# Token selection of an audio-tower kernel rebuilt: token layout, gate in the one-hot, bias MLP, inverse square root, and the order of the work

## The chip, the cores and the metric

The kernel runs on all 8 cores of one Trainium2 chip. Each core takes 4 of the 32 batch elements and shares nothing with the others. The metric is the device time of the slowest core in microseconds (us), the median of several runs. Engines are named as in the profile: PE (TensorE), PEld (its weight loads), DVE (VectorE), ACT (ScalarE), POOL (GpSimd), SP (SyncE, which here only issues DMAs).

## What is computed

For each element, x is 375 tokens of 64 features. A score per token is its dot product with a vector; the best 187 tokens are kept, in order of score, and each is multiplied by the sigmoid of its score. Attention with 8 heads of 8 features follows, with cosine similarity and a bias from a small MLP over log distances, then a mixture of 8 experts of which 2 are taken:

```python
scores = einsum('bnf,fo->bn', inputs, score_proj); top_idx = top_k(scores, k)[1]
h = take(inputs, top_idx) * sigmoid(take(scores, top_idx))
h = h + attn(layernorm(h)):  q, k, v = heads(x @ qkv_w.T + qkv_b)
    attn = (q / |q|) @ (k / |k|).T * exp(min(logit_scale, log 100)) + bias
    bias = relu(rel @ mlp1_w.T + mlp1_b) @ mlp2_w.T + mlp2_b     # rel: signed log distance
    out = softmax(attn) @ v @ proj_w.T + proj_b
h = h + ffn(layernorm(h)):   2 of 8 gelu experts, weighted by softmax of their logits
```

## The kernel before, in words

There is one program for each engine, written out by hand; an engine does its instructions in that order, and waits on semaphores where it needs another engine's result. So the order of the work is the order of the five lists: SP from line 259, POOL from 314, ACT from 387 (its list of stages from 516), DVE from 609 (its list of stages from 885), PE from 1040 (its list from 1245). The 4 elements are handled in groups `GROUPS = ((0, 1), (1, 1), (2, 2))`: element 0, element 1, and elements 2 and 3 together. Where two elements share a buffer in PSUM the later one waits until the earlier one is read out.

**Selection.** `X` (L131) holds the 375 tokens of an element as 125 partitions x 3 columns x 65 numbers, the 65th being the score. SP loads each element (L262) in runs of 64 numbers. POOL multiplies by the score vector (L332), DVE sums (`sum_score`, L622), PE spreads the scores along a row (`scores_row`, L1043), and DVE counts for each token how many come before it (`rank_column`, L626, three columns) and makes a one-hot matrix (`place_column`, L635, three columns). PE gathers the tokens with it (`gather`, L1053) into `MA`, ACT copies them to `sel` and takes the exponential of the score (L407, L410), and DVE makes the sigmoid and multiplies (`gate_step`, L640).

**Normalisation.** `moments` (L656), `ln_step` (L680) and `normalise` (L689) normalise the kept tokens. PE transposes them (`transpose_tokens`, L1066), ACT copies (`normed_tokens`, L412), PE makes queries, keys and values (`queries_keys_values`, L1076), ACT squares and copies them (L422, L423), DVE finds the lengths (`len_step`, L695) and scales the heads (`scale_heads`, L719). The inverse square root (`rsqrt`, L665) takes `RSQRT = 11` dependent small instructions: two for the first guess and three Newton rounds of three.

**Attention.** The scaled heads go into `stack` in two half-precision parts (ACT `high_parts` L425, `repeated_parts` L432, POOL `low_parts` L349), PE transposes them (`transpose_heads`, L1087), ACT copies the queries (`transposed`, L439) and DVE the keys (`transposed_keys`, L729). Then for 8 half tiles PE makes the logits and DVE their row maxima (`row_max` L1102, `split_max` L738); the maxima go into the queries (`queries_less_max`, L1119 and ACT L443), PE makes the logits a second time (`logits`, L1130), ACT exponentiates (`exps`, L448), PE weighs the values (`weigh`, L1150), and the output passes through PE, ACT and DVE back into the tokens (`attention_out` L457, `outputs_back` L1165, `divide` L747, `normed_outputs` L1173, `normed_out` L464, `project` L1180, `add_attention` L757).

**Bias.** PE multiplies the distances by the first MLP layer (L1254), ACT applies the relu (L400), PE the second layer (L1263), ACT scales (L521), DVE splits into two parts (L910, L914). SP writes the result to DRAM and reads it back with a shift of one per row (L280 to L294).

**Other.** POOL clears `stack`, `V` and `kT` (L338 to L343) after the products. `keep_awake(n)` (L1239) issues n multiplications of an identity that nobody reads. The expert part (L763 to L872, L1187 to L1237) normalises with the same `rsqrt` (`norm_step`, L772), in chunks of elements 0 and 1, 2, and 3.

Of the kernel before, what the change touches and what calls it, by code (L numbers as in the profile page):

```python
# [13 lines left out]
B_ALL, N, C = 32, 375, 64  # L14
# [8 lines left out]
TP, TC = 125, 3  # L23
REL = LQ + NSEL - 1
# [12 lines left out]
RSQRT = 11  # L37
POOL_TILES = 6
NORMED = 1 + RSQRT
LENGTHS = 3 + RSQRT  # L40
# [9 lines left out]
def gated(g):  # L50

    return sum(3 + 2 * kept(k) for k in range(g))
# [29 lines left out]
def audio_tower(nc, x, score_proj, qkv_w, qkv_b, proj_w, proj_b, logit_scale, mlp1_w, mlp1_b,  # L82
# [8 lines left out]
    with ctx:  # L91
# [6 lines left out]
        def sem(name):  # L98
# [14 lines left out]
        qk_scale = sb("qk_scale", [HALF, 2, H])  # L113
# [3 lines left out]
        rel = sb("rel", [2, 2 * REL])  # L117
        m1t = sb("m1t", [2, META])
        m1b = sb("m1b", [META, 1])
        m2t = sb("m2t", [META, H])  # L120
# [10 lines left out]
        X = sb("X", [TP, B, TC, C + 1])  # L131
# [5 lines left out]
        sel = sb("sel", [HALF, 2 * B, C + 1])  # L137
        egate = sb("egate", [HALF, 2 * B])
        gate = sb("gate", [HALF, 2 * B])
# [3 lines left out]
        ln_i = sb("ln_i", [HALF, 2 * B], i32)  # L143
# [7 lines left out]
        len_i = sb("len_i", [HALF, B, 4 * H], i32)  # L151
        len_y = sb("len_y", [HALF, B, 4 * H])
# [36 lines left out]
        n_i = sb("n_i", [HALF, MAXTILES], i32)  # L189
# [40 lines left out]
        qkv_at = (s2[:, 0:512], s2[:, 512:1024], MA, MA)  # L230
# [4 lines left out]
        names = """c_wscore c_qkvw c_qkvb c_projw c_projb c_ls c_rel c_m1t c_m1b c_m2 c_moe c_moe2 const_pool const_dve  # L235
            const_act const_pe experts_ready q_stored k_stored q_loaded k_loaded products score ranks_row rank_done
            onehot_done gathered sel_out qT1_out gate_steps ln_steps xn_done xnT_ready xnT_out qkv_ready qkv_out len_steps
# [5 lines left out]
        (c_wscore, c_qkvw, c_qkvb, c_projw, c_projb, c_ls, c_rel, c_m1t, c_m1b, c_m2, c_moe, c_moe2, const_pool, const_dve,  # L243
         const_act, const_pe, experts_ready, q_stored, k_stored, q_loaded, k_loaded, products, score, ranks_row, rank_done,
         onehot_done, gathered, sel_out, qT1_out, gate_steps, ln_steps, xn_done, xnT_ready, xnT_out, qkv_ready, qkv_out, len_steps,
# [7 lines left out]
        x_v = x.rearrange("b (p c) f -> b p c f", c=TC)  # L253
# [5 lines left out]
        def _(sp):  # L259
            sp.dma_start(wscore[:, :], score_proj.rearrange("f o -> o f").broadcast_to([TP, C])).then_inc(c_wscore, 16)  # L260
            for b in range(B):
                sp.dma_start(X[:, b, :, 0:C], x_v[b, :, :, :]).then_inc(x_loaded[b], 16)  # L262
# [7 lines left out]
            sp.dma_start(w1raw[0:C, :, :], W1.rearrange("e d h -> d e h")).then_inc(c_moe, 16)  # L270
            sp.dma_start(w1raw[C:2 * C, :, :], W1.rearrange("e d h -> d e h")).then_inc(c_moe, 16)
            sp.dma_start(wr_raw[0:C, :], Wr).then_inc(c_moe, 16)
            sp.dma_start(wr_raw[C:2 * C, :], Wr).then_inc(c_moe, 16)
            for row in range(2):
                sp.dma_start(b2raw[row:row + 1, :], b2.rearrange("(o e) d -> o (e d)", o=1)).then_inc(c_moe, 16)


            sp.wait_ge(const_dve, 1)
            sp.wait_ge(const_act, 5)
            sp.dma_start(bias_dram[2, :, :], dist16[:, 2, :]).then_inc(q_stored, 16)  # L280
            sp.wait_ge(const_dve, 4)
# [11 lines left out]
            for part in range(2):  # L293
                sp.dma_start(bias_k[:, part, :, :], sheared(part, 0, WK)).then_inc(k_loaded, 16)  # L294
            sp.dma_start(w2[:, :, :], W2.rearrange("e h d -> h e d")).then_inc(c_moe2, 16)
# [18 lines left out]
        def _(pool):  # L314
# [12 lines left out]

            pool.wait_ge(c_wscore, 16)
            for b in range(B):

                pool.wait_ge(x_loaded[b], 16)
                nc.gpsimd.tensor_tensor(prod[:, b, :, :], X[:, b, :, 0:C],  # L332
                                        wscore[:, :].rearrange("p (o f) -> p o f", o=1).broadcast_to([TP, TC, C]),
                                        ALU.mult).then_inc(products, 1)

            nc.gpsimd.memset(stack[:, :, :, :, :, :].bitcast(f32), 0.0).then_inc(const_pool, 1)  # L338
            nc.gpsimd.memset(V[:, :, :, :, :], 0.0).then_inc(const_pool, 1)
            pool.wait_ge(const_pool, 10)  # L340
            nc.gpsimd.memset(stack[:, :, :, 1, :, 24:25].rearrange("p b t h o -> p (b t) (h o)"), 1.0).then_inc(const_pool, 1)
            nc.gpsimd.memset(V[0:HALF, :, :, :, D:D + 1].rearrange("p b t h o -> p (b t) (h o)"), 1.0).then_inc(const_pool, 1)
            nc.gpsimd.memset(kT[:, :, :, :, :].bitcast(f32), 0.0).then_inc(const_pool, 1)  # L343
            nc.gpsimd.memset(flip16[:, :].bitcast(f32), 0.0).then_inc(const_pool, 1)
            pool.wait_ge(const_pool, 14)
            nc.gpsimd.affine_select(out=flip16[:, :], in_=flip16[:, :], compare_op=ALU.not_equal, fill=1.0,
                                    base=1 - HALF, pattern=[[1, HALF]], channel_multiplier=1).then_inc(const_pool, 1)
# [39 lines left out]
        def _(act):  # L387
# [158 lines left out]
            for u in range(3):  # L546
                exps(0, u)
# [61 lines left out]
        def _(dve):  # L609
# [119 lines left out]
            def transposed_keys(b, hh):  # L729
# [3 lines left out]
                if hh == 0:  # L733
                    dve.wait_ge(const_pool, PADS)
# [733 lines left out]
```

## Time and profile before

| | us |
|---|---|
| median of 3 runs (lowest, highest) | 122.49 (122.33, 122.77) |
| the profiled execution | 122.41 |
| its span, on its slowest core (core 5) | 120.7 |
| spans of the 8 cores | 116.7 to 120.7 |

The profiled execution's time is 1.7 us more than the span of its slowest core, which is the stretch between the first and the last instruction that the profiler saw. Rows give start, length, engine, line and operation, output and inputs with their shapes, and, in brackets, how long the engine sat idle before and what ended that.

### The profile page before, as it was taken

The numbers are of one execution on the slowest core, as the hardware profiler recorded it, in microseconds if no ns is written. First come the engines' busy times: TensorE is split into PE (matmuls) and PEld (weight loads), VectorE is DVE, ScalarE is ACT, GpSimd is POOL, SyncE is SP. The second block draws the span as 40 slices with busy tenths as digits, with TensorE's granted clock in tenths as the row PEclk, the third lists the DMA queues.
The fourth block names the chain that finished last, engine by engine and source line by source line (L and its number), as shares of the span: only waits on it lengthen the run. The fifth ranks groups of instructions, "written<-read, shape, count | busy, mean of one in ns | idle before, by whom it ended". The sixth has DMA issues, their size and how long they took to land. (4 is left out here: it accounts for less than half of the span.)

```text
span 120.7 us, 2467 instructions; the slowest of 8 cores (116.7 to 120.7 us)
## 1 busy us (share of the span) xinstructions
PE 98.7 (82%) x843; PEld 70.6 (59%) x843; DVE 94.6 (78%) x370; ACT 50.1 (41%) x133; POOL 31.1 (26%) x66
## 2 busy tenths in 40 slices
PE   2809508999997759797889988999899999999960
PEld 2714106289985425575527834785487588788850
DVE  6018999899099797968597387578988899999993
ACT  4001101131305750484516921654377966637330
POOL 7226991000004000030000394000000003757830
PEclk9999999999999995999999999999999999999999
DMA  0232610000799000000000000000000000000000
GB/s 4 28 76 57 156 22 0 0 5 9 144 191 179 21 0 5 3 3 0 0 0 5 0 0 0 0 5 0 0 0 5 3 0 5 8 11 8 16 14 16
DMA packets 8900, 3.01 MB, mean 25 GB/s; under 512 B 5523, under 2 KB 8884, under 8 KB 8888
## 3 DMA queue, kind: packets, MB, share of 16 engines
q1 hardware_dynamic: 7778, 2.84, 11.6%
q10 hardware_dynamic: 1110, 0.01, 0.5%
q8 instruction: 7, 0.11, 0.4%
q14 instruction: 5, 0.04, 0.1%
HBM read 2.64 MB, written 0.21 MB: 24 GB/s over the span
## 5 line engine op out<-in xcount | busy, mean ns | idle before, releaser
L743 DVE TENSOR_REDUCE stack<-s 94x2 f16<-94x374 f32 x32 | 17.0, 545 | 4.1 <-PE s L1116 3.7
L453 ACT ACTIVATE P<-s 94x376 f32<-94x376 f32 (+1 forms) x32 | 15.2, 479 | 6.9 <-PE s L1145 6.7
L379 POOL TENSOR_TENSOR yw<-yw 94x256 f32<-94x256 f32 (+2 forms) x18 | 9.1, 503 | 30.8 <-DVE yw L854 29.8
L1141 PE MATMUL s<-bias_k,flip 96*94 96x376 f16 (+1 forms) x64 | 15.8, 328 | 1.2 <-ACT qT L446 0.7
L353 POOL TENSOR_TENSOR stack<-qn,stack 94x128 f16<-94x128 f32 x8 | 3.2, 424 | 47.0 <-ACT stack L428 47.0
L1243 PE MATMUL s<-ident 128*128 128x128 f16 (+1 forms) x114 | 12.7, 288 | 2.3 <-POOL ident L320 2.3
L1114 PE MATMUL s<-bias_q,flip 96*94 96x374 f16 x32 | 11.4, 357 | 3.8 <-DVE stack L743 2.2
L1243 PEld LDWEIGHTS s<-ident 128*128 128x128 f16 (+1 forms) x114 | 11.6, 150 | 2.6 <-POOL ident L320 2.3
L500 ACT ACTIVATE hT<-s,b1c 128x188 f32<-128x188 f32 x32 | 11.3, 421 | 3.0 <-PE s L1209 2.9
L1116 PE MATMUL s<-kT,qT 128*94 128x374 f16 x32 | 10.9, 341 | 0.0
L1061 PE MATMUL MA<-X,onehot 125*94 125x65 f32 x48 | 6.7, 310 | 5.1 <-DVE onehot L637 5.1
L1061 PEld LDWEIGHTS MA<-X,onehot 125*94 125x94 f32 x48 | 6.1, 221 | 7.6 <-DVE onehot L637 6.4
L1145 PE MATMUL s<-qT,kT 128*94 128x188 f16 (+1 forms) x64 | 10.4, 243 | 0.0
L1232 PE MATMUL s<-w,hT 128*94 128x64 f32 x96 | 10.0, 249 | 0.0
L1114 PEld LDWEIGHTS s<-bias_q,flip 96*94 96x94 f16 x32 | 3.9, 122 | 10.4 <-DVE stack L743 7.2
L1232 PEld LDWEIGHTS s<-w,hT 128*94 128x94 f32 x96 | 8.8, 162 | 1.4 <-issue 1.1
L637 DVE TENSOR_SCALAR onehot<-place,rank 125x188 f32<-125x188 f32 x12 | 9.4, 825 | 0.0
L1145 PEld LDWEIGHTS s<-qT,kT 128*94 128x94 f16 (+1 forms) x64 | 7.8, 122 | 2.4
L1141 PEld LDWEIGHTS s<-bias_k,flip 96*94 96x94 f16 (+1 forms) x64 | 6.2, 122 | 4.2 <-ACT qT L446 1.5
L736 DVE COPY kT<-s 32x376 f16<-32x376 f16 x16 | 5.6, 349 | 3.8 <-ACT qT L441 3.4
L1160 PE MATMUL MB<-P,V 93*32 93x188 f32 (+1 forms) x128 | 7.8, 332 | 0.0
L1209 PE MATMUL s<-xsT,w1s 128*128 128x188 f16 x64 | 7.8, 245 | 0.0
(176 smaller groups left out, 188.1 us busy)
## 6 DMA issues: line engine op xcount, KB each, us to landing
bias_k<-bias_scratch SPq DMA_DIRECT2D x2, 423.0 KB, 8.6
w1raw<-in_L_ffn_W_dram SPq DMA_DIRECT2D x2, 256.0 KB
bias_q<-bias_scratch SPq DMA_DIRECT2D x1, 421.5 KB, 5.8
X<-in_x_dram SPq DMA_DIRECT2D x4, 93.8 KB
w<-in_L_ffn_W_dram SPq DMA_DIRECT2D x1, 256.0 KB
out_dram<-yo SPq DMA_DIRECT2D x4, 23.5 KB
out_dram<-yo SPq DMA_DIRECT2D x4, 23.2 KB
w_raw<-in_L_attn_qkv_w_dram SPq DMA_DIRECT2D x2, 24.0 KB, 2.4
```

Source lines behind the costliest of these rows:

```text
L379: nc.gpsimd.tensor_tensor(yw[:, m, 0:half, :], yw[:, m, 0:half, :], yw[:, m, half:2 * half, :], ALU.add).then_inc(y_sum, 1)
L453: nc.scalar.activation(P[0:rows, pair, 2 * k:2 * k + 2, :].rearrange("p j l -> p (j l)"), s2[0:rows, 512 * k:512 * k + 2 * LQ], ACT.Exp, s ...
L500: nc.scalar.activation(hT[:, e, 2 * b:2 * b + 2, :].rearrange("p t l -> p (t l)"), layer1[n % 4][:, 0:LQ], ACT.Gelu, bias=b1c[:, e:e + 1], ...
L637: nc.vector.tensor_scalar(onehot[:, b, c, :], place[:, :], rank[:, b, c:c + 1], None, ALU.is_equal).then_inc(onehot_done, 1)
L743: nc.vector.tensor_reduce(stack[:, b, half, 0, 2 * j:2 * j + 2, 24:25], s1[0:HALF, 512 * (n % 2):512 * (n % 2) + 2 * NSEL].rearrange("p (h ...
L1061: last = mm(MA[0:HALF, at:at + C + 1], onehot[:, b, c, half * HALF:(half + 1) * HALF], X[:, b, c, :], start=c == 0, stop=c == TC - 1)
L1114: mm(o.rearrange("p (h m) -> p h m", h=2), flip16[:, :], bias_q[:, 2 * j:2 * j + 2, shear:shear + NSEL], start=True, stop=False)
L1116: mm(o.rearrange("p (h m) -> p h m", h=2), qT1[:, b, g, half * HALF:(half + 1) * HALF], kT[:, b, g, hh:hh + 2, 0:NSEL], start=False, stop= ...
L1141: mm(s2[0:rows, at:at + 2 * LQ].rearrange("p (h l) -> p h l", h=2), flip16[:, 0:rows], bias_k[:, part, h0:h0 + 2, shear:shear + LQ], start ...
L1145: last = mm(s2[0:rows, at + j * LQ:at + (j + 1) * LQ], kT[:, b, g, 2 * k + j, tile * HALF:tile * HALF + rows], qT2[:, g, :], start=False, ...
L1232: last = mm(o[:, (e - at) * C:(e - at + 1) * C], hT[:, e, m, :], w2[:, e, :], start=False, stop=True, skip_group_check=True)
L1243: mm(s2[:, 1536:1664], operand[:, :], operand[:, :], start=True, stop=True)
```

## The change

The tokens of an element are loaded as runs of 192 numbers into 120 partitions, the last 5 partitions of all four elements by a DMA of their own; the score gets a tile of its own (`sc`). The gate is computed from all 375 scores and multiplied into the one-hot, so that the gathered tokens come out gated, straight into `hsel`. Element 0's product moves from POOL to DVE. The first MLP layer and its relu become one activation of the distances, which are loaded to 96 partitions. The clearing of `stack`, `V` and `kT` moves from POOL to DVE and ACT, at the start. `rsqrt` has 8 steps (a cubic round and a Newton round), and the logit scale goes into the squared length. The bias loads are issued ahead of the expert weights. In ACT's list `hidden` makes the scaled MLP bias, the 96x748 relu and the second layer's weights, `gate_exps` the exponentials of a group's scores (those of group 2 wait for element 3's), `empty_values` clears `V`, and `distances` makes three 8x374 activations. The lists of DVE, ACT and PE are reordered. The diff is cut: arguments are shortened, several calls of a list stand on one line, loops are written short, and of the reordered lists only the new order stands (the old one is in the kernel's lines named above).

```diff
+TQ = 120
-RSQRT = 11
+RSQRT = 8
@@ sync
-            sp.dma_start(wscore[:, :], ...)
-            for b in range(B):
-                sp.dma_start(X[:, b, :, 0:C], x_v[b, :, :, :]).then_inc(x_loaded[b], 16)
+            def tokens_in(b): sp.dma_start(X[0:TQ, b, :, :]..., x_v[b, 0:TQ, :]).then_inc(x_loaded[b], 16)
+            tokens_in(0)
+            sp.dma_start(X[TQ:TP, :, :, :]..., x_v[:, TQ:TP, :]...).then_inc(x_rest, 16)
+            for b in range(1, B):
+                tokens_in(b)
...
@@ gpsimd
-            for b in range(B):
+            for b in range(1, B):
                 nc.gpsimd.tensor_tensor(prod[:, b, :, :], X[:, b, :, :], ...)
-            nc.gpsimd.memset(stack...); memset(V...); memset(kT...)
+            pool.wait_ge(dist_fwd, 2)
+            nc.gpsimd.tensor_tensor(dist16[:, 1, 1:1 + REL], dist, dist16[:, 0, ...], ALU.subtract)
@@ scalar
+            act.dma_start(wscore...); act.dma_start(rel[:, :], rel_log.broadcast_to([META, 1 + 2 * REL]))
+            act.dma_start(m1w...); act.dma_start(m1b...); act.dma_start(m2raw...); act.dma_start(m2b...)
...
+            hidden()
+            gate_exps(0)
+            empty_values() 
+            distances() 
+            gate_exps(1)
             gathered_tokens(0)
...
             normed_tokens(0)
             queries_keys_values(0)
+            gathered_tokens(1)
+            gate_exps(2)
             high_parts(0)
             repeated_parts(0)
+            transposed(0)
+            queries_less_max(0)
+            exps(0, 0)
             normed_tokens(1)
+            exps(0, 1)
             queries_keys_values(1)
+            exps(0, 2)
             gathered_tokens(2)
+            exps(0, 3); exps(0, 4); high_parts(1); repeated_parts(1)
+            exps(0, 5); exps(0, 6); transposed(1); exps(0, 7)
             scaled_weights()
             high_weights()
             queries_less_max(1)
             exps(1, 0)
             attention_out(0)
+            normed_tokens(2); exps(1, 1)
+            queries_keys_values(2); exps(1, 2)
+            queries_keys_values(3)
             exps(1, 3)
             normed_out(0)
             exps(1, 4)
+            high_parts(2); repeated_parts(2); exps(1, 5); exps(1, 6)
             high_parts(3)
             repeated_parts(3)
             exps(1, 7)
+            transposed(2)
             transposed(3)
@@ vector
+            memset kT (4 of 128x752), stack (5 parts), V's ones
...
+            dve.wait_ge(c_rel, 16); dve.wait_ge(c_m1, 32)
+            nc.vector.scalar_tensor_tensor(m1c, m1w[:, 0:1], rel[:, 0:1], m1b, ALU.mult, ALU.add)
+            def product(b): wait c_wscore, x_loaded[b], x_rest; prod = X * wscore
+            def gates_open(g): wait gate_exp; egate + 1; reciprocal
             def place_column(b, c):
-                tensor_scalar(onehot, place, rank[c], None, ALU.is_equal)
+                tensor_scalar(onehot, place, rank[c], gate[c], ALU.is_equal, ALU.mult)
...
+            product(0); sum_score(0); gates_open(0)
+            rank_column(0, 0); rank_column(0, 1); place_column(0, 0)
+            rank_column(0, 2); place_column(0, 1); place_column(0, 2)
             sum_score(1)
+            ls = min(ls, LOG100); gates_open(1); rank_column(1, 0)
             moments(0); ln_step(0, ...); normalise(0)
+            sum_score(2)
+            rank_column(1, 1); place_column(1, 0); rank_column(1, 2)
+            place_column(1, 1); place_column(1, 2)
             len_step(0, ...); scale_heads(0)
+            sum_score(3); rank_column(2, 0..2)
+            transposed_keys(0, 0..3)
             moments(1)
+            gates_open(2)
+            for n in range(8): ln_step(1, n); split_max(0, n)
+            ln_step(1, 8); normalise(1)
+            for c in range(TC): rank_column(3, c); place_column(2, c)
+            for n in range(LENGTHS): len_step(1, n); place_column(3, n) if n < TC
+            scale_heads(1); moments(2)
+            ln_step(2, ...) with transposed_keys(1, 0..3) after step 6
             normalise(2)
+            prio = prio_i
+            split_max(1, 0..7)
+            len_step(2, ...)
             scale_heads(2)
             scale_heads(3)
@@ tensor
+            transpose m2raw; keep_awake(6)
             scores_row(0)
+            for r in (1, 0): mm(s2..., m2t, hid[:, r * REL:(r + 1) * REL])
             gather(0)
+            scores_row(1)
             ...                  # four weight transposes
-            keep_awake(30)
+            keep_awake(20)
             transpose_tokens(0)
-            keep_awake(10)
             queries_keys_values(0)
-            keep_awake(12)
+            scores_row(2); gather(1)
             scores_row(3)
-            keep_awake(26)
+            keep_awake(16)
             transpose_heads(0)
+            keep_awake(6)
             row_max(0, 0..7)
-            keep_awake(12)
+            keep_awake(6)
             queries_less_max(0)
+            logits(0, 0); transpose_tokens(1); logits(0, 1); queries_keys_values(1)
+            logits(0, 2); logits(0, 3); gather(2); gather(3)
+            logits(0, 4); logits(0, 5); logits(0, 6)
             transpose_heads(1)
+            logits(0, 7); row_max(1, 0); row_max(1, 1); weigh(0, 0)
+            row_max(1, 2..4); weigh(0, 1); row_max(1, 5..7)
             queries_less_max(1)
             weigh(0, 2)
             logits(1, 0)
             weigh(0, 3)
+            transpose_tokens(2); logits(1, 1); queries_keys_values(2)
+            logits(1, 2); queries_keys_values(3)
             outputs_back(0)
             logits(1, 3); logits(1, 4)
             normed_outputs(0)
+            logits(1, 5); project(0); logits(1, 6); logits(1, 7)
             transpose_heads(2)
```

## Rows read from the trace of the kernel before

**Rows 1.** The page: busy time of the engines.
```profile
PE 98.7 (82%) x843; PEld 70.6 (59%) x843; DVE 94.6 (78%) x370; ACT 50.1 (41%) x133; POOL 31.1 (26%) x66
```
**Rows 2.** Timeline of core 5, its first 14 us: start, length, engine, line, operation.
```profile
1.15 0.69 DVE L611 MEMSET xnT<- 1x752 f32 x1 [0.19 <-issue]
...
2.25 0.33 ACTq L392 DMA_DIRECT2D m1b<-in_L_attn_mlp_b_dram  x1
...
7.66 0.57 POOL L332 TENSOR_TENSOR prod<-X,wscore 125x192 f32<-125x192 f32 x1 [4.01 <-DMA X<-in_x_dram]
...
8.26 0.35 DVE L624 TENSOR_REDUCE X<-prod 125x3 f32<-125x192 f32 x1 [5.06 <-POOL prod L332]
...
8.76 0.96 PE L1049 MATMUL s<-ident,X 125*125 125x125 f32 x3 [3.14 <-DVE X L624]
...
9.76 0.61 DVE L631 SCALAR_TENSOR_TENSOR flags<-s,X,before 125x375 f16<-125x375 f32 x1
```
**Rows 3.** DMA issues of core 5: tile, queue, size, us from issue to landing.
```profile
m1b<-in_L_attn_mlp_b_dram ACTq DMA_DIRECT2D x1, 0.4 KB, 4.6
```
**Rows 4.** Timeline of core 5, 11 to 30 us.
```profile
11.35 7.00 DVE L637 TENSOR_SCALAR onehot<-place,rank 125x188 f32<-125x188 f32 x3
13.18 1.80 POOL L339 MEMSET V<- 94x2048 f32 x1
...
18.41 2.18 PE L1061 MATMUL MA<-X,onehot 125*94 125x65 f32 x12 [4.79 <-DVE onehot L637]
...
19.92 0.75 DVE L637 TENSOR_SCALAR onehot<-place,rank 125x188 f32<-125x188 f32 x3
...
20.52 1.42 PE L1263 MATMUL s<-hid,m2t 96*8 96x374 f32 x2
...
23.73 0.16 DVE L674 SCALAR_TENSOR_TENSOR ln_t<-ln_y 94x2 f32<-94x2 f32 x1
23.92 0.16 DVE L676 TENSOR_TENSOR ln_t<-ln_t,ln_v 94x2 f32<-94x2 f32 x1
...
27.01 3.27 PE L1243 MATMUL s<-ident 128*128 128x128 f16 x29
```
**Rows 5.** Timeline of core 5, 30 to 42 us.
```profile
32.28 0.83 PE L1243 MATMUL s<-ident 128*128 128x128 f16 x12
...
36.20 0.42 DVE L723 TENSOR_TENSOR qn<-qkv,qk_factor 94x256 f32<-94x256 f32 x1
...
39.97 1.49 DVE L736 COPY kT<-s 32x376 f16<-32x376 f16 x4 [0.62 <-ACT qT L441]
...
40.83 0.33 PE L1114 MATMUL s<-bias_q,flip 96*94 96x374 f16 x1 [0.22 <-DVE kT L736]
```
**Rows 6.** The page: row maxima (DVE) and exponentials (ACT), count, busy us, mean ns.
```profile
L743 DVE TENSOR_REDUCE stack<-s 94x2 f16<-94x374 f32 x32 | 17.0, 545 | 4.1 <-PE s L1116 3.7
L453 ACT ACTIVATE P<-s 94x376 f32<-94x376 f32 (+1 forms) x32 | 15.2, 479 | 6.9 <-PE s L1145 6.7
```
**Rows 7.** Timeline of core 5, 59 to 70 us.
```profile
59.58 0.67 DVE L701 TENSOR_REDUCE len_v<-sq 94x64 f32<-94x512 f32 x1
...
62.59 0.22 DVE L676 TENSOR_TENSOR len_t<-len_t,len_v 94x64 f32<-94x64 f32 x1
...
62.84 0.22 DVE L678 SCALAR_TENSOR_TENSOR len_y<-len_t,len_y 94x64 f32<-94x64 f32 x1
...
68.47 1.49 DVE L736 COPY kT<-s 32x376 f16<-32x376 f16 x4 [1.76 <-ACT qT L441]
```
**Rows 8.** Core 5 by stretches: busy us (x instructions) by engine, granted PE clock, DMA.
```profile
46.00:48.00 2.00, 1.98 (x13) 1.24 (x12) 1.60 (x5) 0.00 (x0) 0.00 (x0) 0.50 0.03 8
```
**Rows 9.** Core 0 by stretches, the same columns.
```profile
50.00:52.00 2.00, 2.00 (x12) 1.56 (x11) 0.54 (x3) 1.48 (x5) 0.78 (x3) 0.50 0.01 4
```
**Rows 10.** Timeline of core 0: its first row maximum and element 2's keys.
```profile
38.39 0.33 PE L1114 MATMUL s<-bias_q,flip 96*94 96x374 f16 x1 [0.22 <-DVE kT L736]
...
67.73 1.49 DVE L736 COPY kT<-s 32x376 f16<-32x376 f16 x4 [1.74 <-ACT qT L441]
```

More of the change, by code:

```diff
@@ L50, in gated @@
 def gated(g):
-    return sum(3 + 2 * kept(k) for k in range(g))
+    return sum(2 * kept(k) for k in range(g))
 def chunk_tiles(c):
@@ L394, in _ @@
-            act.dma_start(m2b[:, :], mlp2_b.rearrange("(n o) -> n o", o=1)).then_inc(c_m2, 16)
-            act.wait_ge(c_m1b, 16)
-            for r in range(2):
-                act.wait_ge(const_pe, r + 1)
-                nc.scalar.activation(hid[:, r * REL:(r + 1) * REL], s2[0:META, 512 * r:512 * r + REL], ACT.Relu,
-                                     bias=m1b[:, :]).then_inc(const_act, 1)
+            act.dma_start(wscore[:, :], score_proj.rearrange("f o -> o f").broadcast_to([TP, C])).then_inc(c_wscore, 16)
@@ new lines, in _, with hidden @@
+            one = ident[C:C + 1, C:C + 1]
+            nc.scalar.activation(xnT[C:C + 1, :, :].rearrange("p b l -> p (b l)"), one.broadcast_to([1, B * LQ]), ACT.Copy)
+            nc.scalar.activation(onT[C:C + 1, :], one.broadcast_to([1, LQ]), ACT.Copy).then_inc(ones_done, 1)
+            def hidden():
+                act.wait_ge(c_m2, 32)
+                nc.scalar.activation(m2bs[:, :], m2b[:, :], ACT.Copy, scale=KSCALE).then_inc(m2t_done, 1)
+                act.wait_ge(c_rel, 16)
+                act.wait_ge(m1c_done, 1)
+                nc.scalar.activation(hid[:, :], rel[:, 1:1 + 2 * REL], ACT.Relu, bias=m1c[:, :],
+                                     scale=m1w[:, 1:2]).then_inc(hid_done, 1)
+                act.wait_ge(m2_turned, 1)
+                nc.scalar.activation(m2t[:, :], MB[0:META, 0:H], ACT.Copy).then_inc(m2t_done, 1)
@@ L514, in high_weights @@
                 nc.scalar.activation(b2hl[:, 0, :], b2raw[:, :], ACT.Copy).then_inc(experts_ready, 1)
-            gathered_tokens(0)
-            act.wait_ge(const_dve, 2)
-            for r in range(2):
-                act.wait_ge(const_pe, 3 + r)
-                nc.scalar.activation(dist[:, :] if r == 0 else dist16[:, 2, 1:1 + REL],
-                                     s2[0:H, 1024 + 512 * r:1024 + 512 * r + REL], ACT.Identity,
-                                     bias=m2bs[:, :], scale=KSCALE).then_inc(const_act, 1)
@@ L541, in _ @@
             gathered_tokens(2)
+            exps(0, 3)
+            exps(0, 4)
+            high_parts(1)
+            repeated_parts(1)
+            exps(0, 5)
+            exps(0, 6)
+            transposed(1)
+            exps(0, 7)
             scaled_weights()
             high_weights()
-            queries_less_max(0)
-            for u in range(3):
-                exps(0, u)
-            high_parts(1)
-            exps(0, 3)
-            repeated_parts(1)
-            exps(0, 4)
-            transposed(1)
@@ L656, in moments @@
+                dve.wait_ge(gate_done, 2 * g + 2)
+                nc.vector.tensor_scalar(onehot[:, b, c, :], place[:, :], rank[:, b, c:c + 1], gate[:, b, c:c + 1],
+                                        ALU.is_equal, ALU.mult).then_inc(onehot_done, 1)
             def moments(g):
-                k, t0, n = gated(g) + 3, 2 * GROUPS[g][0], kept(g)
-                held(dve, gate_steps, k, spare)
+                k, t0, n = gated(g), 2 * GROUPS[g][0], kept(g)
+                held(dve, sel_out, g + 1, spare)
@@ L978, in _ @@
                 if n >= 4:
-                    for i in range(3 * (n - 4), 3 * (n - 3)):
+                    for i in range(3 * (n - 4), min(3 * (n - 3), NORMED)):
                         norm_step(0, i)
```

459 lines of the change are left out of this document (239 added, 220 removed).

## The prediction, made before the result was seen

> **What bounds the kernel now.** I read the page first: no engine is busy throughout [rows 1], so the time lies in chains between engines, and these are read from the timeline of the slowest core, core 5 (span 120.7; the execution 122.41, 0.08 under the median). It has four stretches. Up to 9.76 everything waits for the first tokens, whose product starts on POOL at 7.66 [rows 2]. From there to 40.83, for 31.1 us, the front makes element 0's keys, and ends in its first row maximum [rows 5]. From 40.83 to 68.47, for 27.6 us, elements 0 and 1 go through attention while the tokens of 2 and 3 are normalised, until element 2's keys are copied [rows 7]. The other 52.2 us are attention of 2 and 3 and the experts.
>
> In the front one row stands out: the first three one-hots take 7.00 us while POOL's clearing (1.80 for one of its memsets) runs beside them; the next three take 0.75 [rows 4]. PE waits for the seven at the gather. The rest of the front is mostly small dependent DVE steps, 0.19 apart for 94x2 [rows 4].
>
> **The start.** Clearing `kT` on DVE is 4 memsets of 752 numbers at 0.69 [rows 2], 2.8 us, and the smaller parts add, by their counts at the same rate, some 1.2; from 0.9 on that ends at about 5, and the cast to `place` at 5.4. This costs nothing as long as DVE has to wait: before element 0's product it now waits for the MLP's bias, fourth DMA on ACT's queue. Before, that DMA was issued at 2.25 [rows 2] and landed 4.6 later [rows 3], at 6.85, on this core. Now 288 KB of distances go ahead of it, but no runs of single numbers; I take the same landing. So the wider token rows gain nothing here: the tokens could be there earlier, and the queue on DVE (m1c, then product, sum, ranks) stands behind the bias; PE's has the second layer's weights, the next two DMAs, ahead of the scores, and I let them land in time for that. If the bias came early, the start would be bound by the clearing. Then 0.15 for m1c, about 0.4 for the product (POOL took 0.57), the sum 0.35, the spreading of scores 0.96 [rows 2] and 0.25 of hand-overs: the first rank at 9.0 instead of 9.76, **minus 0.8**. Bounds: 7.4 (DVE's clearing alone decides) and 10.5 (the distances delay the bias by 1.5).
>
> Here the Trainium skill speaks against the change ("SBUF — State Buffer", section on the two sides of SBUF): a DVE operation with two inputs in SBUF and a POOL operation that reads SBUF exclude each other. By that, element 0's product on DVE could wait for POOL's three products of 0.57 [rows 2], and the sum would be up to 1.7 higher. I expect those products to be over by then.
>
> **The front, from the first rank (0) to the first row maximum.** POOL has nothing to clear any more, so one-hots cost about 0.25 each, between ranks. That takes 6.2 us off DVE [rows 4]. A second operation in the one-hot may cost the fast pace: at most 0.15 each, 1.8 over twelve, half of it covered. But PE is then late: it must do both bias layers first, 2 x 1.42, then the gather 2.18 [rows 4], to 5.05, then element 1's scores 0.96, to 6.05; DVE's list has element 1's first rank (0.54) ahead of the moments. Then 0.7 for moments, nine steps of 0.19, two normalisations 0.5: 9.5. Transposing, ACT's copy, queries and keys, squares with their hand-overs: 12.4. Then DVE has had element 1's ranks and one-hots beside this, at no cost (2.1 us, covered by those 2.9). The length: reduction 0.42, nine steps of 0.22, scaling 0.42 [rows 5]: 15.3. Each inverse root has three steps fewer, each length four; this stretch holds one of each, 1.5 us together. Then element 3's sum 0.35, its scores on PE 0.96, 16 idle multiplications at 0.11 (29 took 3.27 [rows 4]) 1.75: 18.5. Transposes of the heads, ACT's copy and two of four key copies [rows 5]: 20.7. ACT's exponential for the last gates waits for element 3's sum too, but is off this chain by 1.5. So the front takes 20.7 instead of 31.1: **minus 10.4**. All PE terms here are at the slow clock, which is what its rows show up to the long burst of multiplications at 27 us: 0.11 each there, 0.07 at 32 [rows 4, 5], that is, 1.2 and 2.4 GHz by their length. At the fast one the front would be 18.6, minus 12.4; this is the lower bound.
>
> The bias to DRAM and back costs nothing: ACT makes it some 4 us after the first rank, the first row maximum is 16 us later, and SP now issues these loads ahead of the expert weights, which nobody needs before. Its subtraction on POOL is covered by POOL's wait for element 0's heads. If the loads came late, PE would wait ahead of the first row maximum, with all of attention behind it.
>
> **The middle, from the first row maximum (0) to element 2's keys.** Here the work that the front left out comes back. Before, element 1 was normalised and all ranks done by then. Now DVE does the rest of the key copies 0.6, moments and gates 0.95, then eight pairs of a step and a row maximum (0.55 [rows 6]; 0.57 a pair): 6.4. First logits 7.4. But element 1's tokens are only transposed after those logits; copy, queries and keys on PE, squares: 10.2; length and three one-hots: 13.4. ACT then has the gathered copy and two exponentials of 0.48 [rows 6] ahead of element 1's parts, POOL the low parts, PE the transposes: its keys are copied from 16.6 on. Then key copies 1.5, two steps and four normalisations: 19.6. Eight row maxima at 0.56: 24.1. Logits of element 1 at 25.3. And only between these does PE make queries and keys of 2 and 3, sharing one buffer: the last squares are ready at 30.4. DVE, idle for 6 us, now does the lengths: 0.67 and nine steps 0.25 apart [rows 7], two scalings 0.8, to 34.1, then the division for element 0, to 34.7. ACT has stood at `normed_out(0)` for 3 us, since the division comes after the scalings in DVE's list; behind it are queued four exponentials and the parts of element 2. Transposes, copies and these: element 2's keys at 38.8 instead of 27.6, **plus 11.2**. Lower bound plus 9.5, if hand-overs are half of what I allow; upper plus 14, next but one part.
>
> **The rest.** The same work; three steps fewer in each of three chunks, nine steps at 0.19 at most, 1.7, part of them beside other DVE work: **minus 0.8** (0.2 to 1.6).
>
> Sum: -0.8 - 10.4 + 11.2 - 0.8 = -0.8, or **121.6 us** on 122.41. This case's own range is 120 to 123: start and one-hots make most of it.
>
> **Rivals.** *The clock falls in the middle* (slower). While row maxima trickle, PE stands for half the time; the granted clock went to 0.50 behind that stretch [rows 8], on core 0 until 52 us [rows 9], and core 0 needs 29.3 us from its first row maximum to element 2's keys [rows 10] against 27.6, 1.7 more. The new order has a second such stretch (row maxima of element 1 without the queries and keys of 2 and 3 between them) and the 3 us at `normed_out(0)`. Once 1.7 and once some 1.3, as fewer logits lie behind the second: 121.6 + 3.0 = 124.6. It decides if the clock is 0.50 when element 1's logits begin. Against it: the other rows of such stretches, with weighing between, kept the clock. The Trainium skill ("TensorE: Matmul & The Clock Gate", Part 1) has the slow state as the default that only sustained work lifts, which is this rival's rule; by it the front would also be slow to its end, as I took it.
>
> *The front's gain is kept in part* (faster). If PE is fast in the front (minus 2 there), the bias lands early (minus 1) and the middle overlaps better than the lists suggest (minus 1.7): 121.6 - 4.7 = 116.9. For it: DVE has at least 10 us less to do in all (6.2 in one-hots, some 4 in steps and gates). Against it: the order of the lists.
>
> *The one-hots stay slow.* If not POOL's clearing but the first use of the instruction made them slow, 6.2 comes back: 127.8. Against: the next three are fast when POOL has finished.
>
> **How the numbers follow.** Forecast 0.45, clock 0.30, gain kept 0.20, slow one-hots 0.05. The range leaves out the last and the tails of clock and gain: 117.0 to 125.5. 0.3%, or 0.37 us, is about what a measurement of this kernel can tell from no change. The forecast's 120 to 123 gives 0.26 faster, 0.11 same and 0.08 slower; clock 0.02 same and 0.28 slower; gain 0.20 faster; slow one-hots 0.05 slower. So faster 0.46, same 0.13, slower 0.41.
>
> **What would show it.** Right: one-hots of 0.3 or less each; first rank near 9, behind the bias and not behind the tokens; first row maximum near 29 to 30 on the slowest core; element 1's logits 25 us later; DVE idle for 6 us before the lengths of 2 and 3; ACT idle for 3 us at `normed_out(0)`; element 2's keys near 68. Wrong: element 2's keys before 65 (the middle overlaps) or after 71 (the clock, then 0.50 in that stretch).

## The result, and the profile after

The changed kernel is slower: 139.85 us (138.81 to 140.10 in 4 runs) against 122.63 for the kernel before beside it, a ratio of 1.139 (95% interval 1.132 to 1.145). That is outside the range of 117.0 to 125.5. The profiled execution took 139.89, its slowest core, core 7, a span of 138.1. Medians here and below are of all runs; the ratios are of the fast ones alone.

The page of the changed kernel answers to [rows 1]: busy time by engine, then PE's busy tenths and its granted clock in 40 slices of 3.45 us.

```profile
PE 117.0 (85%) x794; PEld 81.9 (59%) x794; DVE 89.7 (65%) x343; ACT 53.2 (39%) x138; POOL 24.8 (18%) x61
...
PE   3659979677989995879993969999989999999970
...
PEclk9999999999999999555555555555999999999998
```

DVE has 4.9 us less to do, as the change meant. PE has 49 instructions fewer and yet 18.3 us more busy time. The third row says why: by the record PE had half its clock for twelve slices.

Four landmarks put the difference in its place. All are starts on the slowest core, except the last, the end of the last DVE instruction.

| us | before, core 5 | after, core 7 | longer by |
|---|---|---|---|
| first rank | 9.76 | 10.20 | +0.4 |
| first row maximum (0) | 40.83 | 30.07 | -11.2 since the last |
| keys of element 2 copied | 68.47 | 80.33 | +22.6 |
| keys of element 3 copied | 75.12 | 89.76 | +2.8 |
| end | 118.66 | 136.12 | +2.8 |

The front is right: 19.9 us from the first rank to the first row maximum, where I had 20.7 and before took 31.1. This is the timeline of core 7 there.

```profile
7.37 1.81 POOL L344 TENSOR_TENSOR prod<-X,wscore 125x192 f32<-125x192 f32 x3 [3.26 <-DMA X<-in_x_dram]
7.96 0.77 DVE L668 TENSOR_TENSOR prod<-X,wscore 125x192 f32<-125x192 f32 x1
...
10.20 0.61 DVE L696 SCALAR_TENSOR_TENSOR flags<-s,sc,before 125x375 f16<-125x375 f32 x1 [0.17 <-PE s L1095]
...
11.26 0.37 DVE L704 TENSOR_SCALAR onehot<-place,rank,gate 125x188 f32<-125x188 f32 x1
...
12.08 0.66 DVE L704 TENSOR_SCALAR onehot<-place,rank,gate 125x188 f32<-125x188 f32 x2
```

Three one-hots now take 1.0 us (0.37 each) where three took 7.0 [rows 4]. The loss is in the middle, and there the same kind of row tells it twice. Core 7 from 30 to 81 us:

```profile
30.07 0.52 PE L1168 MATMUL s<-bias_q,flip 96*94 96x374 f16 x1 [0.78 <-DVE kT L786]
...
52.91 0.36 PE L1168 MATMUL s<-bias_q,flip 96*94 96x374 f16 x1 [0.74 <-DVE kT L786]
...
55.74 0.54 PE L1168 MATMUL s<-bias_q,flip 96*94 96x374 f16 x1 [1.08 <-DVE stack L793]
...
70.47 0.38 ACT L457 ACTIVATE sq<-MA 94x256 f32<-94x256 f32 x1 [0.96 <-PE MA L1137]
70.88 0.68 DVE L756 TENSOR_REDUCE len_v<-sq 94x64 f32<-94x512 f32 x1 [9.13 <-ACT sq L457]
...
74.54 0.24 DVE L801 RECIPROCAL rz<-MB 94x16 f32<-94x16 f32 x1
...
75.78 0.32 ACT L502 ACTIVATE onT<-MB 64x188 f32<-64x188 f32 x1 [2.98 <-PE MB L1230]
...
80.33 1.49 DVE L786 COPY kT<-s 32x376 f16<-32x376 f16 x4 [5.23 <-ACT qT L476]
```

First, the length of one multiplication: 0.52, then 0.36 in element 1's first row maximum, and 0.54 again from its third on; this form took 0.33 in [rows 5]. Second, the order: DVE stands idle for 9.1 us before the lengths of elements 2 and 3, and ACT for 3.0 at the first normed outputs, both where the prediction put them (6 and 3). Core 0, whose recorded clock agrees with these lengths, by stretches of 10 us (busy PE, PEld, DVE, ACT, POOL with counts, granted clock, DMA):

```profile
40.00:50.00 10.00, 10.00 (x51) 8.45 (x50) 5.03 (x26) 3.88 (x11) 0.00 (x0) 0.50 0.00 1
50.00:60.00 10.00, 9.18 (x48) 4.32 (x46) 6.77 (x23) 4.99 (x12) 1.16 (x4) 0.50 0.01 2
60.00:70.00 10.00, 9.29 (x47) 5.34 (x46) 1.65 (x3) 3.64 (x8) 0.00 (x0) 0.50 0.00 0
70.00:80.00 10.00, 7.91 (x41) 6.17 (x39) 3.86 (x14) 4.37 (x14) 1.68 (x6) 0.50 0.00 0
80.00:90.00 10.00, 8.65 (x50) 3.55 (x48) 5.85 (x13) 1.09 (x3) 3.99 (x6) 0.50 0.01 2
```

Before, the clock was 0.50 in the middle once, for up to ten us. Now it is 0.50, 1.2 of 2.4 GHz, from element 1's row maxima to some 90 us on all eight cores, apart from a few us on some, and on cores 0 and 2 already from element 0's row maxima on.

### The profile page after: what moved, and what is told of

Its sections match the earlier page's. It is cut to its first block and busy times, and to the rows that moved or that the text cites. A ratio compares the mean times of both kernels' runs of the same rounds, so it can differ in the third digit from the quotient of the medians.

```text
span 138.1 us, 2357 instructions; the slowest of 8 cores (131.1 to 138.1 us)
## 1 busy us (share of the span) xinstructions
PE 117.0 (85%) x794; PEld 81.9 (59%) x794; DVE 89.7 (65%) x343; ACT 53.2 (39%) x138; POOL 24.8 (18%) x61
## 5 line engine op out<-in xcount | busy, mean ns | idle before, releaser
L1195 PE MATMUL s<-bias_k,flip 96*94 96x376 f16 (+1 forms) x64 | 22.1, 438 | 0.8 <-ACT qT L481 0.7
L1168 PE MATMUL s<-bias_q,flip 96*94 96x374 f16 x32 | 15.5, 484 | 5.2 <-DVE kT L786 3.1
L1170 PE MATMUL s<-kT,qT 128*94 128x374 f16 x32 | 14.9, 467 | 0.0
L1199 PE MATMUL s<-qT,kT 128*94 128x188 f16 (+1 forms) x64 | 13.9, 311 | 0.0
L1199 PEld LDWEIGHTS s<-qT,kT 128*94 128x94 f16 (+1 forms) x64 | 10.7, 167 | 5.1
L1297 PE MATMUL s<-ident 128*128 128x128 f16 (+1 forms) x68 | 10.1, 338 | 2.3 <-POOL ident L326 2.3
L1195 PEld LDWEIGHTS s<-bias_k,flip 96*94 96x94 f16 (+1 forms) x64 | 9.1, 168 | 3.9 <-ACT qT L481 1.7
L1297 PEld LDWEIGHTS s<-ident 128*128 128x128 f16 (+1 forms) x68 | 8.9, 186 | 2.6 <-POOL ident L326 2.3
L1214 PE MATMUL MB<-P,V 93*32 93x188 f32 (+1 forms) x128 | 10.1, 414 | 0.0
L1111 PE MATMUL MA<-X,onehot 125*94 125x64 f32 x48 | 8.2, 365 | 0.0
## 6 DMA issues: line engine op xcount, KB each, us to landing
out_dram<-yo SPq DMA_DIRECT2D x4, 23.2 KB
```

Source lines behind the costliest of these rows:

```text
L1111: last = mm(MA[0:HALF, at:at + C], onehot[:, b, c, half * HALF:(half + 1) * HALF], X[:, b, c, :], start=c == 0, stop=c == TC - 1)
L1168: mm(o.rearrange("p (h m) -> p h m", h=2), flip16[:, :], bias_q[:, 2 * j:2 * j + 2, shear:shear + NSEL], start=True, stop=False)
L1170: mm(o.rearrange("p (h m) -> p h m", h=2), qT1[:, b, g, half * HALF:(half + 1) * HALF], kT[:, b, g, hh:hh + 2, 0:NSEL], start=False, stop= ...
L1195: mm(s2[0:rows, at:at + 2 * LQ].rearrange("p (h l) -> p h l", h=2), flip16[:, 0:rows], bias_k[:, part, h0:h0 + 2, shear:shear + LQ], start ...
L1199: last = mm(s2[0:rows, at + j * LQ:at + (j + 1) * LQ], kT[:, b, g, 2 * k + j, tile * HALF:tile * HALF + rows], qT2[:, g, :], start=False, ...
L1214: last = mm(MB[QW * hh:QW * hh + QW, g * LQ:(g + 1) * LQ], V[0:rows, b, tile, 4 * g + hh, :], P[0:rows, u, hh, :], start=tile == 0, stop=t ...
```

## The experiments

Every kernel here computes all of the reference. Landmarks are from the slowest core, unless a core is named.

**1. The clock alone.** Idle multiplications where PE waits, 82 more in all, nothing moved:

```diff
             for n in range(8): row_max(0, n)
-            keep_awake(6)
+            keep_awake(24)
...
             row_max(1, n)
+            keep_awake(3)        # each of the eight
+            keep_awake(12)       # behind them
...
+            keep_awake(16)
             normed_outputs(0)
...
+            keep_awake(12)
             row_max(2, 0)
```

> The changed kernel with idle multiplications added where PE waits in the middle: 24 instead of 6 after element 0's row maxima, 3 after each of element 1's eight row maxima, 12 behind these, 16 ahead of the stand at the first normed outputs, 12 ahead of element 2's row maxima. Nothing else is moved. Theory A (the loss is PE's clock: at 0.50 from about 30 to 95 us the same work takes twice as long): the clock is 1.00 from about 45 on, element 1's to element 2's keys take about 22 us instead of 28, and the kernel 125 to 129 us. Theory B (the loss is the order of the lists, and the low clock only fills time in which PE would have waited): the clock rises too, but the time stays above 136.

Measured: 129.1 us, ratio to before 1.051 (1.044 to 1.057), so 10.8 less than the changed kernel, for more work on PE; just over theory A's band, far from B's. Core 0 by stretches:

```profile
40.00:50.00 10.00, 7.93 (x71) 6.46 (x72) 7.62 (x38) 6.28 (x18) 1.16 (x4) 1.00 0.01 3
50.00:60.00 10.00, 8.88 (x98) 5.69 (x99) 6.18 (x17) 3.75 (x9) 0.00 (x0) 1.00 0.00 0
60.00:70.00 10.00, 7.02 (x58) 5.53 (x55) 3.86 (x14) 4.98 (x14) 0.68 (x2) 0.95 0.01 2
70.00:80.00 10.00, 8.82 (x85) 5.02 (x84) 6.49 (x16) 2.98 (x9) 4.99 (x10) 0.88 0.01 2
```

Its first row maximum, and element 2's keys:

```profile
30.93 0.52 PE L1168 MATMUL s<-bias_q,flip 96*94 96x374 f16 x1 [0.78 <-DVE kT L786]
...
72.41 1.49 DVE L786 COPY kT<-s 32x376 f16<-32x376 f16 x4 [4.67 <-ACT qT L476]
```

From element 1's to element 2's keys core 0 now takes 23.2 us, in the changed kernel 28.2. But even so it needs 41.5 us from its first row maximum to element 2's keys; on the mean of the cores it is 42.3, and before 28.2: the order has a price of its own, 14 us. This is an estimate, since the idle multiplications' own time is in it, and what was still slow in either kernel.

**2. One burst alone.** Only the 24 behind element 0's row maxima.

> The changed kernel with 24 instead of 6 idle multiplications after element 0's row maxima, and nothing else. Theory A in its strong form (once up, the clock stays up through the chain of element 1): 126 to 130 us. Theory A in its weak form (the clock falls again in element 1's row maxima): up at about 42 instead of 51 us, then 0.50 from 55 to 90 as now; 134 to 138. Theory B: 139 to 141.

Measured: 137.4 us, ratio 1.119 (1.110 to 1.128): the weak form. Core 5:

```profile
36.81 0.52 PE L1170 MATMUL s<-kT,qT 128*94 128x374 f16 x1
37.12 1.82 PE L1297 MATMUL s<-ident 128*128 128x128 f16 x24
...
40.10 0.33 PE L1199 MATMUL s<-qT,kT 128*94 128x188 f16 x2
```

The burst is entered at the slow clock and left at the fast one, on all eight cores: the next rows of 376 columns, which start at 37.7 to 40.9 us, have the fast length. In the changed kernel they had it again at 38 to 52 us on six cores, and on cores 0 and 2 not before 93. What this is worth shows between element 0's and element 1's keys: 18.9 to 19.3 us on every core, where the changed kernel took 22.8 to 22.9 on cores 0, 2, 4 and 7. The fast clock holds through element 0's logits; at 52.3 the row multiplications of core 5 are at the slow length again, with element 1's row maxima. So with the first slow stretch mended, the second one starts all the same, in element 1's row maxima, as the rival in the prediction had it.

**3. The order alone, and both.** Transposes, queries and keys of elements 2 and 3 go back among element 1's row maxima, on PE, and on ACT ahead of element 1's second logits; on DVE the first two steps of their lengths go behind the last two row maxima (cut here):

```diff
             row_max(1, 1)
             weigh(0, 0)
+            transpose_tokens(2)
             row_max(1, 2)
...
+            queries_keys_values(2)
             row_max(1, 4)
             weigh(0, 1)
+            queries_keys_values(3)
```

> The changed kernel with the transposes, queries and keys of elements 2 and 3 put back among element 1's row maxima (PE, ACT), and the first two steps of their lengths behind the last two row maxima (DVE); the rest of the order and all multiplications as changed. Theory B: the division for element 0 no longer stands behind squares that come after element 1's second logits, so element 2's keys come 6 to 8 us sooner; 130 to 133 us, at whatever clock. Theory A: PE at 0.50 is the limit there, and the chain only gets 1 to 3 us shorter: 136 to 139, unless the fuller list lifts the clock too, which the granted clock from 55 to 70 us would show.

Measured: 134.5 us; its runs spread from 130.4 to 136.1, so no interval is given. The median lies between the bands, and only the fastest run in theory B's; in the profiled run the mean clock of the cores was still 0.78 to 0.89. Then with the multiplications of experiment 1:

> Both edits at once on the changed kernel: queries and keys of elements 2 and 3 among element 1's row maxima, and the added idle multiplications. Theory C (what the first runs left of A and B: clock and order are two losses, of about 11 and 5 us, that add): 121 to 125 us, element 1's to element 2's keys in 17 to 20 us. Theory A (the clock alone, the order only shifted it): 128 to 130, as with the multiplications alone.

Measured: 123.28 us, ratio 1.004 (1.000 to 1.009). Theory C holds: from 139.85 the multiplications take 10.8, and the order another 5.8 (129.1 to 123.28), and the kernel is level with the one before. It is so with a front that is 11 us shorter: from the first row maximum to element 2's keys it still takes 8.8 us more than before, on the mean of the cores (37.1 for 28.2). Element 1's to element 2's keys take 19.0 us on core 1, before 14.2:

```profile
49.92 1.49 DVE L786 COPY kT<-s 32x376 f16<-32x376 f16 x4
...
68.93 1.49 DVE L786 COPY kT<-s 32x376 f16<-32x376 f16 x4 [5.05 <-ACT qT L476]
```

**4. What is left of the order.** Before's sequence also for the parts, transposes and copies of element 2; on DVE a third step of the lengths goes among the row maxima (cut here, with two smaller moves).

```diff
             exps(1, 1)               # ACT
+            high_parts(2)
             exps(1, 2)
+            repeated_parts(2)
             exps(1, 3)
             normed_out(0)
             exps(1, 4)
-            high_parts(2)
-            repeated_parts(2)
+            transposed(2)
...
             normed_outputs(0)        # PE
+            transpose_heads(2)
             logits(1, 5)
```

> The kernel with both edits (queries and keys of 2 and 3 early, idle multiplications), with before's order also in ACT's, DVE's and PE's lists between element 1's row maxima and element 2's keys: parts, transposes and copies of element 2 ahead of the last exponentials. Theory B for what is left: element 1's to element 2's keys in 15 to 17 us instead of 19.0 (before: 14.2), and 119.5 to 121.5. Rival (the exponentials or PE's list bind there): 18.5 to 19.5 us, and 122.5 to 124.

Measured: 120.84 us, ratio 0.988 (0.983 to 0.993), and 16.7 us between the two key copies, here on core 7: the lists were binding, by 2.3 us.

```profile
49.04 1.49 DVE L786 COPY kT<-s 32x376 f16<-32x376 f16 x4
...
65.74 1.49 DVE L786 COPY kT<-s 32x376 f16<-32x376 f16 x4 [2.64 <-ACT qT L476]
```

**5. The burst of before taken away.** `keep_awake(12)` behind element 0's row maxima left out of the kernel before.

> The kernel before, without its 12 idle multiplications behind element 0's row maxima. Theory A: the clock, which falls there to 0.50 and was back at 50 to 52 us, now comes back later, by 60 us or after; the kernel takes 125 us or more. Theory B: 0.7 us of PE's list saved, or nothing; 121.8 to 122.8.

Measured: 123.94 us, ratio 1.010 (1.005 to 1.014), between the bands. After the slow stretch the first row at the fast length starts at 52.5 us on the mean of the cores (50.8 to 53.7), before at 49.3 (45.6 to 52.3). So a missing burst costs there, but before's order gets out of the slow clock without it. It doesn't tell A from B.

**6. The start.** The combined MLP bias after the score sum on DVE, the second layer's weights after the scores on PE, on top of experiment 3's second kernel.

```diff
             product(0); sum_score(0)
+            m1c = m1w[:, 0:1] * rel[:, 0:1] + m1b     # DVE, was ahead of product(0)
...
+            keep_awake(6); scores_row(0)               # PE, was behind the turning of m2raw
             transpose m2raw
```

> The kernel with both edits, and the MLP's bias and second-layer weights taken off the path to the first rank: on DVE the combined bias comes after element 0's score sum, on PE the turning of the second layer after element 0's scores. Theory S1 (the first rank comes late because two lists stand behind small DMAs of ACT's queue): first rank 1 to 2 us sooner on most cores, near 8.8 instead of 10.3, and 0 to 1.5 us off the whole. Theory S2 (it is the tokens or DVE's clearing that come late): first rank within 0.4 us of what it was, no gain in the whole.

Measured: 123.92 us, ratio 1.013 (1.008 to 1.019); mean first rank over the cores 10.8, with 11.0 without the edit. No gain, S2's numbers; but not S2's reason, as core 1 shows:

```profile
5.79 0.36 DVE L664 TENSOR_TENSOR prod<-X,wscore 125x192 f32<-125x192 f32 x1 [0.28 <-DMA X<-in_x_dram]
6.18 0.35 DVE L673 TENSOR_REDUCE sc<-prod 125x3 f32<-125x192 f32 x1
...
7.83 0.20 ACT L406 ACTIVATE m2bs<-m2b 8x1 f32<-8x1 f32 x1 [1.49 <-DMA m2b<-in_L_attn_mlp_b_dram]
7.94 0.99 ACT L409 ACTIVATE hid<-rel,m1c,m1w 96x748 f32<-96x748 f32 x1
...
9.12 0.17 DVE L680 TENSOR_SCALAR egate<-egate 125x3 f32<-125x3 f32 x1 [1.65 <-ACT egate L431]
...
9.42 0.60 DVE L692 SCALAR_TENSOR_TENSOR flags<-s,sc,before 125x375 f16<-125x375 f32 x1
```

The sum is done at 6.5, and the rank still starts at 9.4: DVE's list has the gate ahead of it, whose exponential stands behind the MLP's relu on ACT, and the relu behind the second layer's bias, for whose DMA ACT waited 1.5 us. So the next edit puts that exponential first, two ranks ahead of the gate, and element 0's gather ahead of the second layer:

```diff
-            hidden(); gate_exps(0)                     # ACT
+            gate_exps(0); hidden()
...
+            gather(0)                                  # PE
             mm(s2..., m2t, hid...)                     # twice
-            gather(0)
             scores_row(1)
```

> The kernel with both edits and the first start edit, now with element 0's first two ranks ahead of the combined MLP bias on DVE, the gates' exponential ahead of the MLP on ACT, and element 0's gather ahead of the MLP's second layer on PE. Theory S3 (with the first start edit the score sum was early, but the first rank still stood behind the MLP, through the exponential of the gate): first rank some 1 us after the score sum instead of 3, so 1.5 to 2.5 us sooner, the first row maximum 1 to 2 us sooner, the whole 121 to 122.5. Theory S2 (the tokens' landing decides on the slowest core): the cores with early tokens gain, the slowest one less than 0.7.

Measured: 125.7 us, ratio 1.028 (1.022 to 1.034). Both theories miss. The first rank is 2.9 us sooner (8.1 on the mean of the cores), but the first row maximum 1.8 later (32.1 instead of 30.3). Core 0's DVE:

```profile
18.60 0.81 DVE L680 TENSOR_SCALAR egate<-egate 125x3 f32<-125x3 f32 x1 [5.06 <-ACT egate L431]
...
22.52 0.53 DVE L743 TENSOR_SCALAR xn<-hsel,mv,ln_y 94x64 f32<-94x64 f32 x2
```

Now element 1's gate, ahead of element 0's moments in DVE's list, waits 5.1 us: its exponential is behind the three distances on ACT, which had come later, since PE now makes the second layer after the gather. Three lists changed at once here, so what an earlier first rank is worth without this new wait was not measured.

**7. Parts of the change alone, on before's order.** The clearing, moved off POOL:

```diff
-            nc.gpsimd.memset(stack...); memset(V...); memset(kT...)
+            nc.vector.memset(kT[:, b]...), stack (5 parts), V's ones     # DVE, first
+            nc.scalar.activation(V[..., D + 1:QW], ident..., scale=0.0)    # ACT
```

> The kernel before, with only the clearing of stack, V and the keys moved from POOL to DVE and ACT at the start, in the changed kernel's form. The prediction's step: the first three one-hots fall from 7.0 to about 0.75 us together, element 0's first row maximum comes 4 to 6 us sooner, as PE is then the later one (both bias layers and the gathers), and with before's order behind it, 117 to 119 us. Rival (slow first use, not POOL's clearing): one-hots stay near 7 us, 122 to 123.

Measured: 118.44 us, ratio 0.955 (0.946 to 0.964). Core 6:

```profile
11.77 0.77 DVE L642 TENSOR_SCALAR onehot<-place,rank 125x188 f32<-125x188 f32 x3
...
14.18 0.77 DVE L642 TENSOR_SCALAR onehot<-place,rank 125x188 f32<-125x188 f32 x3
```

The first row maximum is 4.7 us sooner on the mean of the cores (34.1 for 38.8), and nearly all of that, 4.2, reaches the end. In the kernel before, the one-hots were not slow all along, but held up: on core 5 each of the first two ends 0.11 us after one of POOL's memsets (of `V`, 13.18 to 14.98 [rows 4], and of `kT`), and the third takes 0.30:

```profile
11.35 3.73 DVE L637 TENSOR_SCALAR onehot<-place,rank 125x188 f32<-125x188 f32 x1
15.01 3.12 DVE L637 TENSOR_SCALAR onehot<-place,rank 125x188 f32<-125x188 f32 x1
15.28 2.74 POOL L343 MEMSET kT<- 128x3008 f32 x1
...
18.05 0.30 DVE L637 TENSOR_SCALAR onehot<-place,rank 125x188 f32<-125x188 f32 x1
```

The inverse root of 8 steps:

> The kernel before, with only the inverse square root of 8 steps in place of 11. The prediction's terms for the shorter root (about 1.5 us in the front, 0.8 in the last stretch): 120 to 121 us. Rival (the steps lie between other work of DVE, and in the last stretch DVE waits for PE anyway): the stretch from element 3's keys to the end stays within 0.2 us of its 43.5, and the whole is 121.7 to 122.6.

Measured: 122.27 us, ratio 0.998 (0.993 to 1.002), no difference that can be told. From element 3's keys to the end it takes 43.7 us, before 43.5.

**8. A version that beats both.** The two parts together, then with idle multiplications inside element 0's row maxima:

```diff
             for n in range(8):
                 row_max(0, n)
+                keep_awake(3)
             keep_awake(12)
```

> The kernel before with two parts of the change: the clearing off POOL, and the inverse square root of 8 steps. If the two are independent: 118.4 less 0.4, so 117.6 to 118.4. If the shorter root lies on the path once the one-hots do not (its two roots of the front, six steps of about 0.2): 116.8 to 117.6.

Measured: 117.81 us, ratio 0.959 (0.953 to 0.964), within 0.6 of the clearing alone.

> The kernel with these two parts, and 3 idle multiplications behind each of element 0's row maxima, where the clock still falls to 0.50 for some 5 us in every kernel. Theory A, if PE's clock at this place limits anything in before's order: the clock stays at 1.00 from 33 to 45 us, and the kernel is 0.5 to 1.5 us faster than without them. Rival (there DVE's row maxima set the pace, and the multiplications only stand in PE's list): the same within 0.3, or up to 1 us slower.

Measured: 115.66 us, ratio 0.943 (0.938 to 0.948), another 2.1 us, where 0.5 to 1.5 were expected. Core 3 by stretches, and below it core 5 without the new multiplications:

```profile
30.00:40.00 10.00, 8.00 (x86) 6.17 (x84) 8.98 (x32) 5.54 (x14) 1.24 (x4) 1.00 0.47 80
40.00:50.00 10.00, 8.40 (x77) 6.08 (x76) 7.97 (x39) 4.95 (x13) 1.16 (x4) 1.00 0.01 2
...
40.00:50.00 10.00, 9.15 (x62) 5.88 (x62) 7.17 (x36) 3.62 (x10) 1.16 (x4) 0.75 0.01 3
```

The clock no longer falls: 13.3 us from element 0's to element 1's keys on every core, against 14.2 to 14.9 without the multiplications. That is 1.2 us on the mean, within what was expected; in the two profiled runs another 0.8 lie ahead of element 0's first row maximum, where the edit changes nothing.

## Why the prediction was wrong

- **The start**, minus 0.8 in the sum, was plus 0.4 between the slowest cores and plus 2.0 on the mean of the eight (10.3 for 8.4), near the upper bound of 10.5, and past it on three cores. I named the bias DMA as the gate; that much is so (DVE waited 2.3 us for it on core 7), but it let DVE go on at 7.8, where I had it land at 6.85. I left out the gate's exponential behind the MLP on ACT; on core 7 it is done just before the scores for which the first rank waits. Without the wait for the bias alone the first rank comes no sooner (experiment 6).
- **SBUF.** By the Trainium skill ("SBUF — State Buffer", the two sides of SBUF) of a DVE operation with two inputs in SBUF and a POOL operation that reads SBUF the one that starts first holds the shared port for its whole instruction, and the other waits. The trace agrees roughly, with one instruction at a time: on core 7 element 0's product on DVE begins just behind POOL's second product and takes 0.77, where it takes 0.36 alone (experiment 6, core 1); on core 0 it begins just ahead of POOL's third, takes 0.34, and that one takes 0.78 instead of 0.59. So the product stood behind one of POOL's products, and not behind all three, as my 1.7 had it. The cost was 0.4 on core 7. Below, core 7's second product on POOL, and two rows of core 0:

```profile
7.92 0.59 POOL L344 TENSOR_TENSOR prod<-X,wscore 125x192 f32<-125x192 f32 x1
...
8.84 0.34 DVE L668 TENSOR_TENSOR prod<-X,wscore 125x192 f32<-125x192 f32 x1
8.86 0.78 POOL L344 TENSOR_TENSOR prod<-X,wscore 125x192 f32<-125x192 f32 x1
```

- **The front**, minus 10.4, measured minus 11.2, with the steps named, each of them 0.4 to 0.8 sooner than I had it; the clearing alone gives 5.1 of it, on the mean of the cores (experiment 7). PE was at the slow clock, as taken (20 idle multiplications in 2.31 us on core 7).
- **The order in the middle**, plus 11.2 with bounds of 9.5 and 14: at nearly full clock it is 42.3 instead of 28.2 us on the mean of the cores (experiment 1), plus 14.1, the idle multiplications included. The mechanism was right, down to the idle DVE and ACT; the size was at the upper bound. Experiments 3 and 4 take back 5.8 and 2.4 of it by putting work where it was. How the rest splits among element 1's normalisation and the ranks and one-hots of the later elements was not separated.
- **The clock: this is the step that failed.** The sum assumed the fast clock in the middle, and gave the rival with the slow one 0.30 and a price of 3.0. The rival was the case that came, by its own marks: 0.50 when element 1's logits begin, and element 2's keys at 80.3, after 71. Its price was not 3.0 but at least 10.8, what the idle multiplications bring back although they take time themselves. I had priced it from core 0 of before, which took 1.7 us longer with one slow stretch of some ten us [rows 9, 10], and so took for granted that the clock returns after some ten us, while the logits behind the row maxima run. It did so in before. Here it did not for some 40 us, beyond element 2's keys, so the stretches behind paid too: 2.8 us more to element 3's keys, and 2.8 more to the end, which the sum had at nothing. In experiment 1 both are gone (6.7 and 43.7 us on core 0, before 6.7 and 43.5). The Trainium skill ("TensorE: Matmul & The Clock Gate", Part 1) calls the slow clock the default that only sustained work lifts. The trace agrees in so far as a burst of 24 lifts it; but 10.00 busy us out of 10 on core 0 did not; why they did not, no run shows.
- **The rest**, minus 0.8, is nothing: the stretch from element 3's keys to the end takes 43.7 us with the shorter root and 43.5 without. That the nine steps lie beside work that ends later is the likely reason; it was not separated.

Put together: start +0.4, front -11.2, middle +22.6, behind it +5.6, which is the 17.4 between the two spans. Against the forecast that is 1.2 more at the start, 0.8 less in the front, 11.4 more in the middle and 6.4 more behind it, the 18.2 by which it was short. Of the 28.2 lost from the first row maximum on, the runs give back at least 10.8 by the clock and 8.2 by the order (5.8 and 2.4); the other 9 stay open.

## What to carry to other kernels

Ask of every reordering what PE's list looks like where another engine paces it: a chain that PE waits in step with costs its own waits, and then, as here for some 40 us, the clock of what follows. Price a slow clock not by the stretch in which it falls, but up to the row that shows it back. And try the parts of a large change one by one: here the clearing alone was worth 4.2 us, the shorter root nothing that could be told, and the new order, with the clock that came of it, cost more than all the rest gained.

## What the hardware showed that I had not expected

- A fully busy PE may stay slow: on core 0 of the changed kernel it was busy for 10.00 of 10.00 us, with logits and gathers, and the granted clock was 0.50 throughout (the ends of multiplications are modelled in this record), while 24 idle multiplications in a row, 1.82 us on core 5, ended at the fast length on all eight cores (experiment 2).
- The share of busy time hides this: 85% against 82% on the pages, at very different clocks. The mean length of one row shows it: 438 ns for the bias multiplications of the logits on the page after, 328 before.
- The clock's record can be off: on core 7 it reads 1.00 from 30 to 50 us, where 374 columns take 0.52 us, as they do on core 0 at 0.50. Lengths of like rows were the surer sign here.
- Idle multiplications in a stretch that another engine paces were worth 1.2 us of 117.8 by the stretch itself (experiment 8), for 24 more instructions on PE.
- DVE's one-hots beside POOL's memsets were not slowed in proportion but held until a memset ended: 3.73 and 3.12 us instead of 0.30 (experiment 7).
